# Attention in a two-layer model: the first stack loads are issued inside the projection part

**Profiler page.** How to read it: one execution, slowest core, us unless ns; L and a number is a source line. 1 busy time by engine, 2 the same in 40 slices (tenths; PEclk the granted TensorE clock), 3 DMA queues, 4 the chain that set the end, 5 groups by cost and what they waited for, 6 DMA issues and landing times. The chain is left out here.

```text
span 2236.0 us, 42977 instructions
## 1 busy us (share of the span) xinstructions
PE 1897.8 (85%) x13139; PEld 1329.6 (59%) x13139; DVE 1715.8 (77%) x3616; ACT 1224.8 (55%) x2385; POOL 809.3 (36%) x716
## 2 busy tenths in 40 slices
PE   3775999999879999999999988998989985666666
PEld 2443666666557777777777756666666663444343
DVE  5665888888667787787778747788788784898986
ACT  1443666666556766766766635555555643443442
POOL 0332444444345455555555531111121210344443
PEclk9996999999979999999999989999999996787887
DMA  6665222222100000000000000000000000011110
GB/s 216 161 178 141 86 84 84 84 84 84 29 1 1 1 0 0 0 0 0 0 0 0 1 1 1 0 0 0 0 0 0 0 0 19 28 42 38 38 38 24
DMA packets 112785, 81.91 MB, mean 37 GB/s; under 512 B 13960, under 2 KB 105344, under 8 KB 112096
## 3 DMA queue, kind: packets, MB, share of 16 engines
q1 hardware_dynamic: 109000, 75.05, 11.4%
q10 hardware_dynamic: 3736, 6.25, 0.8%
HBM read 49.77 MB, written 27.30 MB: 34 GB/s over the span
## 5 line engine op out<-in xcount | busy, mean ns | idle before, releaser
L1162 POOL TENSOR_TENSOR b_hidlow<-b_hid,b_hidhigh 128x512 fp32r<-128x512 f32 x272 | 350.9, 1290 | 334.6 <-ACT b_hidhigh L1205 334.6
L889 ACT ACTIVATE a_prob<-a_t 128x512 f32<-128x512 f32 x384 | 208.4, 595 | 117.6 <-PE a_t L771 117.6
L1225 ACT ACTIVATE b_act_g<-b_g 128x512 f32<-128x512 f32 x272 | 162.4, 597 | 166.6 <-PE b_c L1118 163.7
L928 DVE TENSOR_REDUCE a_negmax<-a_s 128x4 f32<-128x1024 f32 (+1 forms) x192 | 231.7, 1218 | 24.0 <-PE a_s L750 24.0
L1336 DVE TENSOR_TENSOR b_gu<-b_act_g,b_u 128x512 f32<-128x512 f32 x256 | 174.6, 682 | 90.5 <-ACT b_act_g L1225 90.3
L704 POOL TENSOR_SCALAR_AFFINE_SELECT a_prob<-a_prob 128x512 f32<-128x512 f32 (+1 forms) x192 | 150.3, 814 | 247.0 <-DVE a_mparts L936 244.2
L1205 ACT CAST b_hidhigh<-b_hid 128x512 fp32r<-128x512 f32 x272 | 167.7, 617 | 45.2 <-DVE b_hid L1345 44.2
L1345 DVE TENSOR_TENSOR b_hid<-b_gu,b_c 128x512 f32<-128x512 f32 x256 | 174.3, 681 | 4.2
L1694 POOL TENSOR_TENSOR c_adtu<-upto,c_adt 128x512 f32<-128x512 f32 x64 | 64.7, 1042 | 262.0 <-DVE c_adt L1773 262.0
L1129 PE MATMUL b_out<-b_hidhigh,b_wdhigh 128*128 128x512 f32 x272 | 154.2, 567 | 1.4 <-POOL b_hidlow L1162 1.4
L1529 PE MATMUL c_p<-wconv,c_hpad 128*128 128x256 f32 x512 | 121.5, 387 | 0.0
(11 more groups left out here) (337 smaller groups left out, 4903.0 us busy)
## 6 DMA issues: line engine op xcount, KB each, us to landing
parts_q<-a_partq SPq DMA_DIRECT2D x128, 128.0 KB, 2.3
a_qst<-parts_q SPq DMA_DIRECT2D x128, 128.0 KB
a_kst<-parts_k SPq DMA_DIRECT2D x256, 48.0 KB
parts_k<-a_partk SPq DMA_DIRECT2D x48, 128.0 KB, 2.4
a_kst<-parts_k SPq DMA_DIRECT2D x128, 32.0 KB
d_xg<-xT SPq DMA_DIRECT2D x16, 256.0 KB, 2.3
d_mod<-modrows SPq DMA_DIRECT2D x16, 256.0 KB, 3.1
out<-xT SPq DMA_DIRECT2D x16, 256.0 KB, 2.1
```

Of the source, the lines that this page charges most:

```text
L889: nc.scalar.activation(out, src, ACT.Exp, scale=float(HD) ** -0.5).then_inc(exp_done, 1)
L928: nc.vector.tensor_reduce(out, src, X, ALU.max, negate=True).then_inc(max_done, 1)
L1162: nc.gpsimd.tensor_tensor(hidp[1][:, slot, :], hid[:, (p + s) % 2, :], hidp[0][:, slot, :].bitcast(F32), ALU.subtract).then_inc(hlow_done, 1)
L1225: nc.scalar.activation(act_g[:, (p + s) % 2, :], ps_g[(p + s) % 2][:], ACT.Silu).then_inc(silu_done, 1)
```

**Timings so far.**

| what | value |
|---|---|
| time, median of 3 runs | 2236.65 us (2232.67 to 2239.23) |
| profiled execution, its own time | 2238.9 us |
| its span in the profile | 2236.0 us |
| mean granted TensorE clock | 0.939 |
| busy over the span: PE, DVE, ACT, POOL | 85%, 77%, 55%, 36% |
| stores of parts (`parts_q`, `parts_k`) | 128 and 48 issues of 128 KB, all by SyncE |
| loads of stacks (`a_qst`; `a_kst`) | 128 issues of 128 KB; 256 of 48 KB and 128 of 32 KB, all by SyncE |

**Reference program.**

```python
def _L0_attn_ref(input, Wq, Wk, Wv, Wo, bo):        # input: 32 x 256 x 128
    rx = _rotate(input, sin, cos)
    q, k, v = rx @ Wq.T, rx @ Wk.T, input @ Wv.T
    q, k, v = (split_heads(q), split_heads(k), split_heads(v))   # 16 heads of 8
    scores = jnp.einsum('bhqd,bhkd->bhqk', q, k)
    scores = jnp.where(causal[None, None], scores, -jnp.inf) / np.sqrt(HEAD_SIZE)
    attn = jax.nn.softmax(scores, axis=-1)
    out = jnp.einsum('bhqk,bhkd->bhqd', attn, v)
    return out.transpose(0, 2, 1, 3).reshape(Bx, Tx, Ex) @ Wo.T + bo
...
```

**Modification.** The stack tiles and the part tiles are allocated ahead of both parts, so that they share no place with each other or with the tiles of the attention part. SyncE issues the loads of the first four stacks (32 loads) in the projection part, just before it waits for the third part of group 14 of 0 to 15; the only wait ahead of them is for the stores of group 0. At the end of the projection part SyncE no longer waits for its stores to land. It does so in the attention part, before the first stack is loaded again. A wait on constants loaded at the start of the program moves from SyncE to TensorE and to the end of SyncE's work.

```diff
+def attention_stacks(nc, k):
+    ctx = k.stacks_in
+    k.qst, k.kst = ([ctx.enter_context(nc.sbuf_tensor(f"{n}{s}", [P, HALF, T], BF16)) for s in range(2)]
+                    for n in ("qst", "kst"))
+    k.part_tiles = [[[ctx.enter_context(nc.sbuf_tensor(f"part{m}{t}{s}", [P, GROUP], BF16)) for t in range(3)]
+                     for m in "qk"] for s in range(2)]
+    k.stacks = [[k.ctx.enter_context(nc.semaphore(f"stacks{f}{s}")) for s in range(2)] for f in range(2)]
+    K, PI = HD * NTERM, HALF // 2
+
+    def stack(sp, b, s, f):
+        rows = lambda src, n, par: src[0:n, :, ds(b * T, T)].rearrange(
+            "n (d i r) t -> r (n d) i t", d=HD, r=2)[par][:, PI * f:PI * (f + 1), :]
+        for par in range(2):
+            at = K * par
+            sp.dma_start(k.qst[s][at:at + K, PI * f:PI * (f + 1), :], rows(k.parts[0], NTERM, par)
+                         ).then_inc(k.stacks[f][s], 16)
+            for first, n in TERMS:
+                sp.dma_start(k.kst[s][at:at + n * HD, PI * f:PI * (f + 1), :], rows(k.parts[1], n, par)
+                             ).then_inc(k.stacks[f][s], 16)
+                at += n * HD
+    k.stack = stack
...
-        parts = [[[sb(f"part{m}{t}{s}", [P, GROUP], BF16) for t in range(3)] for m in "qk"] for s in range(2)]
+        parts = k.part_tiles
...
-        stored = [sem(f"stored{s}") for s in range(2)]
+        stored = k.parts_stored = [sem(f"stored{s}") for s in range(2)]
+        k.parts_total = nstore // 2 * (G + 2)
...
         @block.sync
         def _(sp):
             def body(i, s, more=True):
+                if isinstance(i, int) and i == G - 2:
+                    sp.wait_ge(stored[0], 2 * nstore)
+                    for b in range(2):
+                        for f in range(2):
+                            k.stack(sp, b, b, f)
                 sp.wait_ge(low_done, 2 * i + 4)
...
             groups(sp, lambda: None, body)
-            for s in range(2):
-                sp.wait_ge(stored[s], nstore // 2 * (G + 2))
-            sp.wait_ge(k.late, k.nlate)
...
             for s in range(2):
-                for f in range(2):
-                    stack(s, s, f)
+                sp.wait_ge(k.parts_stored[s], k.parts_total)
             with sp.Fori(0, NB // 2 - 1) as i:
                 for s in range(2):
                     for f in range(2):
                         sp.wait_ge(st_ready, 24 * i + 12 * s + 6 * (f + 1))
-                        stack(2 * i + 2 + s, s, f)
+                        k.stack(sp, 2 * i + 2 + s, s, f)
+            sp.wait_ge(k.late, k.nlate)
...
             def prologue():
+                pe.wait_ge(k.late, k.nlate)
                 pe.wait_ge(stacks[0][0], nload)
```

More of the change, by code:

```diff
@@ L615, in attention @@
         UNITS = 3
-        qst = [sb(f"qst{s}", [P, HALF, T], BF16) for s in range(2)]
-        kst = [sb(f"kst{s}", [P, HALF, T], BF16) for s in range(2)]
+        qst, kst = k.qst, k.kst
         vst = [sb(f"vst{s}", [P, 2, HEADS, VW]) for s in range(2)]
@@ L636, in attention @@
         ps_mT = [ps_s[pair_of(f, 2)][:, 0:T // 2].bitcast(BF16) for f in range(2)]
-        stacks = [[sem(f"stacks{f}{s}") for s in range(2)] for f in range(2)]
+        stacks = k.stacks
         (s_ready, max_done, st_ready, exp_done, pv_done, mparts_ready, mT_ready, mT_done, v_done, oT_done, o_ready,
@@ L2135, in program @@
             k.v = l0.enter_context(nc.sbuf_tensor("v", [P, NB * T], F32))
+            k.stacks_in = l0
+            attention_stacks(nc, k)
             attention_inputs(nc, k)
```

**Outcome.** Run time stayed within half a per cent, up by 0.45%.

| | before | after |
|---|---|---|
| time, median of 5 runs | 2237.52 us (2232.67 to 2241.6) | 2248.25 us (2247.32 to 2249.7) |
| span of the profiled execution | 2236.0 us | 2245.6 us |
| mean granted TensorE clock | 0.939 | 0.941 |
| DMA traffic over the span | 81.91 MB | 81.92 MB |

The ratio after to before is 1.0045, with a 95% interval of 1.0033 to 1.0058: the change made the kernel slower, by about 10 us (the interval is 7 to 13 us).

A forecast was written before the change was run, and what follows sets the result against it. SyncE's issuing ahead of the block's end was taken as the bound: 16.6 us of added loads less 8.0 us of removed waits, about +8.7 us, plus up to 3 us for queueing. Forecast 2245.5 us, range 2240.5 to 2251.

The forecast's parts named there:

- SyncE's issuing is the bound: Projection part's end: SyncE's issuing, not the landing of data, bounds; the block's end holds every engine until SyncE arrives.
- SyncE had no room for the loads: Ahead of the block's end: no idle SyncE time; group 13's stores issue until 173.15 us, group 14's follow at once.
- The price of the loads: SyncE ahead of the block's end: four loads take 2.08 us, so issuing 32 adds 16.6 us.
- A surcharge of up to 3 us: SyncE's early loads: up to 3 us more on top of +8.7 us if loads queue behind stores.
- The waits that fall away: Block's end to first score: 2.3 us for landing and 5.7 us for the first stack go, 8.0 us saved.
- Its short sum: Whole kernel: 16.6 us of added issuing less 8.0 us of removed waits, given as about +8.7 us.
- nothing is won later: Attention part: the other three stacks already landed ahead of use, so later steps are the same, only shifted.
- the way to the other side: Early loads issue at 0.25 us each (8 us), first score by 195.5, time 2236 us; no separate chance given.

**Why the prediction was right, and one term mis-sized.**

**The outcome and its cause.** The prediction was 2245.5 us (2240.5 to 2251), slower; measured were 2248.25 us against 2237.52. The main cause of the loss is the one it named: the 32 early loads occupy SyncE for 16.72 us ahead of the end of the projection part's block, and at that end all engines wait for SyncE. Against this stand 7.17 us of waits that fall away, and 16.72 - 7.17 = 9.55 us remain. Counted from the end of the stores of group 13 (of 0 to 15), where the two kernels part, TensorE's first score matmul came 9.60 us later than in the kernel before.

**That SyncE's issuing is the bound.** The prediction read it from idle engines: in the kernel before GpSimd is done at 179.57 us and starts again at 189.80, only 2.3 us after SyncE's last issue. The runs bear it out with one account for five kernels. Each has the issuing time added ahead of the block's end, less the waits that its form removes:

| kernel | loads by SyncE ahead of the end | issuing added | waits removed | sum | first score, local | time against before |
|---|---|---|---|---|---|---|
| all four stacks early (the change) | 32 | 16.72 | 7.17 | +9.55 | +9.60 | +10 (ratio 1.0045) |
| the same bytes in 16 loads | 16 | 12.29 | 7.17 | +5.12 | +5.19 | +6 (1.0027) |
| one stack early | 8 | 4.27 | 7.17 | -2.90 | -2.87 | -3 (0.9987) |
| no early loads, stores drain | 0 | 0 | 1.64 | -1.64 | -1.62 | -1 (0.9997) |
| two stacks early, issued by ScalarE | 0 | 0 | 7.17 | -7.17 | -7.08 | -10 (0.9957) |

All are in us. "Local" means that the offset of each profile ahead of the changed place, up to 1.4 us, is taken out. "Stores drain" means that SyncE does not wait for its stores to land at the block's end, as in the change. The terms are measured in the same traces as the first score (the 7.17 in that of the change, the 1.64 in that of the fourth row), so that the sums meet the traces within 0.1 us is no forecast. It says that nothing else moved: the stores of the last two groups take SyncE 14.1 to 14.2 us in every kernel, and the first score follows SyncE's last issue after 0.84 to 0.85 us in all four kernels that have the first stack early. The last column is the time of the kernel before times the ratio less 1 (2237.52 us for the change, 2238.53 for the others). The interval of the last row is 0.994 to 0.9973, that is -13 to -6 us, and its medians differ by 8.35 us, so the -7 of the trace agrees with it. The fourth row's interval (0.9987 to 1.0007) holds 0, so its small gain is read from the trace alone. That row also clears the tiles' new place, the draining stores and the moved wait on constants, all of which it keeps.

**That SyncE had no room for the loads.** Right. In the kernel before, the stores of group 13 were issued until 173.15 us, and those of group 14 followed from 173.37. The computing engines, on the other hand, were idle from about 180 us on. In a variant ScalarE issued 16 loads from 175.15 to 185.32 us, at no cost to the block's end, and with that the kernel took 2230.18 us against 2238.53.

**The price of the loads.** Right: 16.6 us were read from the four loads of half a stack (2.08 us) in the attention part of the kernel before, and 16.72 were measured. A surcharge of up to 3 us, in case the loads queued behind stores, did not arise.

**The waits that fall away.** This is the term that was mis-sized: 8.0 us, less 0.3 from the block's end to the first score, so 7.7 in all; measured are 7.17. The prediction took the 2.3 us between SyncE's last issue and the restart for the landing of the stores alone. In the kernel that kept all loads in the attention part but no longer waited for the landing, 0.65 us remain there (SyncE's last issue ends at 188.06, GpSimd resumes at 188.71), so the wait itself was worth 1.64 us. The wait for the first stack, between the restart and the first score, was 5.73 us (189.80 to 195.53) and fell to 0.19. Together that is 1.64 + 5.54 = 7.17, after rounding. This is also where most of the prediction's miss lies: its dates put the first score 8.8 us later, 0.8 less than the 9.60 measured; 0.55 of that is this term, the rest is 0.1 for the loads and 0.2 because it let them start right at 173.2. Its short sum, given as +8.7, is 8.6 (16.6 - 8.0) and leaves the 0.3 out.

On the wait for landing, the Trainium skill's page "DMA: Bandwidth & Descriptors", section "Anatomy of one DMA — SWDGE (gpsimd) path", says that most of the roughly 2 us of fixed cost of a DMA is the write's receipt at the target memory, and that this part is heaviest for HBM. It describes DMAs issued by GpSimd; here SyncE issues them. From issue to landing the profile of the kernel before has a median of 2.4 us for the 128 KB stores of the last two groups, near that figure; only 1.64 us of it lie behind the end of the last issue, and only these could be saved.

**That nothing is won later.** Right. The maxima of the scores, which VectorE takes in each attention step, run from 196.9 to 589.9 us before and from 207.1 to 600.1 us after, 393.0 us in both. So having the three later stacks early as well is worth nothing.

**What the prediction left as the way to the other side.** It was that SyncE issues the loads at 0.25 us each, and the time stays at 2236 us. They took 0.52 us (16.72 / 32), and with double size 0.77 us (12.29 / 16).

**Whether moving data, not issuing it, was the limit.** While SyncE issued the 32 loads of the changed kernel, the DMA engines were busy for 42% of the time. With 16 of the loads issued by ScalarE beside SyncE's stores, a group's stores were issued in 7.11 us as ever, and 273 GB/s moved against 204 with the stores alone; the stores took a median of 3.1 us (q) and 2.9 us (k) from issue to landing in place of 2.4, but nothing waited for that. The Trainium skill's page "DMA: Bandwidth & Descriptors", section "Issuing engines are not separate DMA queues", says that DMAs from several engines run on the same 16 DMA engines and interleave, and that issuing from more than one saves only the time of initiating them, which is usually small beside the transfer. The trace agrees that it is the issuing time that is saved, but here that time was not small: it was the bound.

What stays open: that the block's end holds all engines is read from their common restart in every trace, and was not tried by taking the block's end away. All 32 loads beside the stores were not tried from another engine either, only 16. Nor was it tried whether a longer `kst` issue at double size comes from the work of issuing or from busier DMA engines.

**What to carry to other kernels.**

Before a transfer is moved earlier, look at the engine that issues it, not only at the place where its data is awaited: if that engine has no idle time and a barrier waits for it, each issue (0.46 to 0.60 us for a load here) goes onto the path in full, and only the waits removed count against it. Take no more loads early than the first step needs (one stack: about 3 us won; four stacks: about 10 us lost), or give them to an engine that is idle there (two stacks by ScalarE: 7 us won in the trace). And read a gap at a barrier in two parts, the wait ahead of it and the time from there to the restart: of the 2.29 us here, dropping the wait for the landing took away 1.64 and left 0.65.

**What the runs showed of the hardware that was not expected.**

- Issuing a load of twice the size took the same time for one tensor and more for another: a `qst` load 0.60 us at 128 KB and at 256 KB, a `kst` load 0.46 us at 48 or 32 KB and 0.77 us at 96 or 64 KB (means over three). While they ran, the DMA engines were busier. The views by window of the changed kernel and of the one with double loads, within the loads:

```profile
176.00:190.00 14.00, 0.00 (x0) 0.00 (x0) 2.66 (x4) 0.58 (x2) 2.30 (x2) 0.64 0.42 122
```

```profile
176.00:186.00 10.00, 0.86 (x2) 0.00 (x0) 2.47 (x4) 0.73 (x2) 2.30 (x2) 0.50 0.79 167
```

  The DMA share went from 0.42 to 0.79 at 122 and 167 GB/s: in the changed kernel the DMA engines were idle for more than half of the time in which SyncE issued one load after the other. Whether the busier DMA engines are why a `kst` issue takes longer is not shown.
- The same 16 loads took ScalarE 10.17 us to issue (175.15 to 185.32), 0.64 us each, while SyncE issued stores, against 0.52 us each when SyncE issued loads alone; the issuing of SyncE's stores did not slow down. Why ScalarE's issues took longer is not shown.
